# Two waits behind the last conditionals, attention rows added behind the scatters, and the turn of tile 1 ahead of two table loads

## The chip, the core and the metric

One Trainium2 chip, one of its cores. The metric is the device time of one execution in microseconds (us); a kernel's time is the median of its runs. The engines are TensorE (PE; its weight loads are listed as PEld), VectorE (DVE), ScalarE (ACT), GpSimd (POOL) and SyncE (SP, here only a DMA issuer).

## The reference

`x` is 4 x 1024 tokens of width 256. The output is `x + attn(xn) + ffn(xn)` with `xn` the layer-normed `x`.

```python
# attention: one softmax weight per token and head, applied as a causal convolution
z = softmax(einsum('bse,he->bsh', x, W_A) * SCALING, axis=1)
roll = z.transpose(0, 2, 1)[:, :, (i - j) % S] * (j <= i)
out = einsum('bhij,bjhd->bihd', roll, v) ;  out = out @ W_O.T + b_O
# feed-forward: 8 experts of 256 -> 1024 -> 256, two of them per token
for eid in range(e):
    w = sum(where(idx == eid, vals, 0), axis=-1)
    out = out + w[:, None] * (gelu(x_flat @ w1[eid].T) @ w2[eid].T)
```

The reference applies every expert to every token, with a weight of zero for all but two; the kernel computes those two only.

## The kernel before, in words

**Opening (to about 80 us).** The kernel normalizes x, writes it as a pair of bf16 halves, with the gate values, to a table in HBM (`xn_dram`), copies x to `out`, finds for each token its two experts and sorts the 8192 (token, expert) pairs into a list, `idt`, of tiles of 256 rows that have one expert each. How many tiles are used is known only on the chip (`used`, read from `tei`): at least `MAYBE` = 32, at most `NTILE` = 39, and 34 with these inputs. The softmax weights z go to HBM reversed; a Toeplitz table (`toeplitz`, L314 to L317, 1 MB) is read from them for each of the 32 attention units u (`NU`, four batches of eight blocks of rows).

**The main loop** is one body per tile n, written once for each engine (`tile(n, convs, projs)`), with the tiles from 32 on in nested conditionals (`for_tiles`, L266 to L279). Each engine runs its own program in order and meets the others at semaphores; that order is written out by hand:
- GpSimd: gather of the rows of tile n + 2 from the table into `xs[n % 2]` (`gather`, L390, two indirect DMAs), once DVE has read the gates of tile n and the turn of tile n has landed; then, in a tile that has it, `add_rows` (L424), which adds two finished blocks of attention rows to `out` by an accumulating DMA of 256 KB; then two indirect accumulating DMAs, the scatters (L411), that add the 256 rows of y to `out`. Since all of these read, change and write `out`, each waits until the earlier ones have landed (`acc_out`, with `acc_before(n)` the number of accumulates of the tiles ahead of n); only the two scatters of one tile may be in flight together.
- SyncE: per tile a load of a piece of the weights (`load_piece(n + 4)`, L311, 512 KB, into one staging buffer from n = 0 on), the Toeplitz table for two convolutions ahead (`reload`, once the convolution that used its buffer is done), and `x_turn(n + 2)` (L325), two transposing DMAs that turn the gathered rows for TensorE, once gather n + 2 has landed and TensorE has read the buffer.
- TensorE: first matmul of the expert in four quarters (L724, 48 matmuls), the attention convolution of a unit (L643, L646) and its output projection (L697, L706), then the second matmul in two halves m (L749 to L751). The fourth quarter uses the PSUM bank of the first, and so waits for that quarter's gelu (`gelu_done`). The half m of tile n waits for y of tile n - 1 to be read out of its bank.
- ScalarE: the gelu of each quarter twice, once in f32 and once in bf16 (L548, L549), then its part of attention, then `split_hi` (L482), the bf16 upper half of the weight piece that SyncE loaded, for which it waits.
- DVE: the lower half of each gelu (L987), rows of attention with the bias (L971, into a ring `at` of four blocks), `split_lo` (L957), the lower half of the weight piece, then y of both halves (L1004), which wait for `acc_before(n)` accumulates, then the gates of tile n + 1.

Which unit comes in which tile is set by `conv_at` and `proj_at`. Of the projected units every second one, odd u, brings an `add_rows` for its pair: in tile 4, in the even tiles 6 to 26, and in each of tiles 27 to 30, which project two units. Tiles 31 to 33 have no attention work.

**The places that the change touches.** At the end of a tile from n = 31 on GpSimd waits for all its accumulates. SyncE's `x_turn` runs two tiles ahead, for tiles 34 and 35 too when tiles 32 and 33 are used, and from tile 32 on waits for each turn to land. At the start of the loop SyncE issues turn 0, then the loads of W_O and b_O, then the tables of units 2 and 3 (L351, L352), then turn 1.

Of the kernel before, what the change touches and what calls it, by code (L numbers as in the profile page):

```python
# [22 lines left out]
NJ = S // P  # L23
# [4 lines left out]
NTILE = (2 * TOK) // TS + NE - 1  # L28
# [32 lines left out]
def build(nc, x, wlz, wvT, woT, b_o, w1T, w2T, const_f, const_b, const_h, zeros, out):  # L61
# [7 lines left out]
    with ExitStack() as ctx:  # L69
# [174 lines left out]
        def acc_before(n):  # L244

            return 2 * n + sum(u % 2 for m in range(n) for u in proj_at(m))
# [6 lines left out]
        def proj_at(n):  # L253
# [5 lines left out]
            u = LATE + 2 * (n - late)  # L259
            return [u, u + 1] if u < NU else []  # L260

        def out_place(u):

            return u % 2 if u >= LATE else 0

        def for_tiles(eng, run):  # L266


            def units(n):
                run(n, [divmod(u, NJ) for u in conv_at(n)], [divmod(u, NJ) for u in proj_at(n)])  # L270

            for n in range(MAYBE):
                units(n)
            eng.wait_ge(tiles_done, 1)
            used = eng.value_load(tei[0:1, NTILE:NTILE + 1], min_val=2 * TOK // TS, max_val=NTILE)
            with ExitStack() as nest:
                for n in range(MAYBE, NTILE):
                    nest.enter_context(eng.If(used > n))
                    units(n)  # L279

        block = ctx.enter_context(nc.Block())

        @block.sync
        def _(sp):
# [34 lines left out]
            def x_turn(n):  # L319

                sp.wait_ge(g_in[n % 2], 32 * (n // 2) + 32)
                if n > 1:
                    sp.wait_ge(g1_done, 4 * (n - 1))
                for m in range(2):
                    sp.dma_start(xT[:, n % 2, :, :, m * P:(m + 1) * P].rearrange("p l k n -> p (l k) n"),  # L325
                                 xs[:, n % 2, m, 0:2 * D].bitcast(BF16), transpose=True).then_inc(xT_in[n % 2], 16)
                if n >= MAYBE:

                    sp.wait_ge(xT_in[n % 2], 32 * (n // 2) + 32)

            sp.wait_ge(order_done, 1)
            for c in range(PRE):
# [7 lines left out]
                toeplitz(u)  # L340
            load_piece(PRE)
            sp.wait_ge(list_done, 1)
            x_turn(0)
            sp.dma_start(wo[:, :, :], woT.rearrange("(k p) n -> p k n", p=P)).then_inc(wo_in, 16)
            sp.dma_start(bo[:, :], b_o.partition_broadcast(P)).then_inc(wo_in, 16)
            def reload(u):
                if u + 2 < NU:
                    sp.wait_ge(conv_done, u + 1)
                    toeplitz(u + 2)

            for u in range(PC):  # L351
                reload(u)  # L352
            x_turn(1)
            for n in range(MAYBE):
                if 0 < n and n + PRE < NPIECE:
                    load_piece(n + PRE)
                for u in conv_at(n):
                    reload(u)
                x_turn(n + 2)
            sp.wait_ge(tiles_done, 1)  # L360
            used = sp.value_load(tei[0:1, NTILE:NTILE + 1], min_val=2 * TOK // TS, max_val=NTILE)
            with ExitStack() as nest:
                for n in range(MAYBE, NTILE - 2):
                    nest.enter_context(sp.If(used > n))
                    x_turn(n + 2)

        @block.gpsimd
        def _(pool):
# [24 lines left out]
                    ).then_inc(g_in[n % 2], 16)  # L393

            def tile(n, convs, projs):
                ahead = acc_before(n)
                if n + 2 < NTILE:
                    pool.wait_ge(gate_done, n + 1)
                    pool.wait_ge(xT_in[n % 2], 32 * (n // 2) + 32)
                    gather(n + 2)  # L400
                if projs and projs[-1][1] % 2 == 1:
                    add_rows(*projs[-1], ahead)
                    ahead = ahead + 1
                for m in range(2):

                    pool.wait_ge(y_done, 2 * n + m + 1)
                    if n == 0:
                        pool.wait_ge(x_out, 16 * B)
                    if m == 0 and n > 0:
                        pool.wait_ge(acc_out, 16 * ahead)  # L410
                    nc.gpsimd.indirect_dma_start(  # L411
                        out=out[:, :], out_offset=bass.IndirectOffsetOnAxis(
                            ap=idt[:, 2 * n + m:2 * n + m + 1], axis=0),
                        in_=y[:, m, :], in_offset=None, compute_op=ALU.add,
                    ).then_inc(acc_out, 16)
                if n >= MAYBE - 1:
                    pool.wait_ge(acc_out, 16 * acc_before(n + 1))

            def add_rows(b, j, ahead):

                pool.wait_ge(at_done, NJ * b + j + 1)
                pool.wait_ge(acc_out, 16 * ahead)
                k = (j - 1) % 4
                nc.gpsimd.dma_start(out_pair[(NJ // 2) * b + j // 2], at[:, k:k + 2, :],  # L424
                                    accum_op=ALU.add).then_inc(acc_out, 16)
# [8 lines left out]
            pool.wait_ge(list_done, 1)  # L434
            gather(0)
            gather(1)
            for_tiles(pool, tile)

        @block.scalar
        def _(a):  # L440
# [323 lines left out]
        def _(v):  # L764
# [202 lines left out]

            def rows(b, j):

                v.wait_ge(wo_done, NJ * b + j + 1)  # L970
                nc.vector.tensor_tensor(at[:, j % 4, :], ps_o[out_place(NJ * b + j)], bo[:, :],  # L971
                                        ALU.add).then_inc(at_done, 1)

# [8 lines left out]
            def tile(n, convs, projs):  # L982
                for q in range(4):
                    if q == 2 and len(convs) == 2:
                        conv_sum(NJ * convs[0][0] + convs[0][1], *convs[0])
                    v.wait_ge(gelu_done, 4 * n + q + 1)
                    nc.vector.tensor_tensor(gl[:, 2 * q:2 * q + 2, :].rearrange("p c n -> p (c n)"),  # L987
                                            act[:, q % 2, :],
                                            gh[:, 2 * q:2 * q + 2, :].rearrange("p c n -> p (c n)"),
                                            ALU.subtract).then_inc(glo_done, 1)  # L990
                more = n + 1 < NTILE
                if n == 4:
                    v.wait_ge(wo_in, 32)
                if projs and convs:
                    rows(*projs[0])
                if convs:
                    conv_sum(NJ * convs[-1][0] + convs[-1][1], *convs[-1])
                if n + PRE < NPIECE:
                    split_lo(n, *divmod(n + PRE, 4))
                for m in range(2):  # L1000
                    v.wait_ge(g2_done, 2 * n + m + 1)
                    if n > 0:
                        v.wait_ge(acc_out, 16 * acc_before(n))
                    nc.vector.tensor_scalar(y[:, m, :], ps_y[m], gate[:, m:m + 1], None,  # L1004
                                            ALU.mult).then_inc(y_done, 1)
                    if m == 0:
                        for p in projs[1:] if convs else projs:
                            rows(*p)
                if more:
                    gates(n + 1)  # L1010
# [63 lines left out]
```

## Time and profile before

| | |
|---|---|
| runs of before | 541.96, 542.06, 544.56 us, median 542.06 |
| profiled execution | 542.03 us, of which the span 540.2 us |
| TensorE busy | 517.8 us, 96% of the span |
| DVE / ScalarE / GpSimd busy | 47% / 46% / 47% |
| DMA packets | 98.10 MB; SyncE's queue 49.6%, GpSimd's 29.5% of 16 engines' time |

The span is the stretch from the first to the last recorded event; some 1.8 us of the time lie around it. Engine times are those in which the profiler saw an instruction at work; a DMA-issuing instruction on SyncE's queue (SPq) shows when it was issued, not how long its data took. Matmuls overlap, so "busy" means that TensorE never waited, not that it was at its peak.

### The profile page before, as it was taken

The page shows a single profiled execution, that of the slowest core. Times are in us where ns is not written, and L with a number is a line of the kernel's source. Part 1 is how long each engine was busy: PE and PEld are TensorE (multiplying, and loading weights), DVE is VectorE, ACT ScalarE, POOL GpSimd, SP SyncE. Part 2 cuts the span into 40 slices and gives each one's busy share as a digit, 9 for nine tenths or more (in the row PEclk, how much of TensorE's full clock was granted, in tenths as well). Part 3 has the DMA queues.
Part 4 walks back from the last instruction along what each step waited for, and adds up shares of the span by engine and source line. Part 5 has one row for each costly group of instructions (what it writes and reads, how often), then busy time and mean ns, then how long its engine had stood idle before and what let it go on. Part 6 is the DMA issues. An engine that isn't in the chain of part 4 may idle for free.

```text
span 540.2 us, 13739 instructions
## 1 busy us (share of the span) xinstructions
PE 517.8 (96%) x4974; PEld 461.4 (85%) x4974; DVE 254.2 (47%) x523; ACT 248.5 (46%) x462; POOL 253.5 (47%) x237
## 2 busy tenths in 40 slices
PE   8999798999999999999999999999999999999990
PEld 7987676999889999999999999999999998888880
DVE  5849864444443444444544354444444544333330
ACT  4956464444443444453544444444444444444430
POOL 3999033233344453534353545454434544454633
PEclk9999799999999999999999999999999999999996
DMA  9794669899977777888989888988777676455663
GB/s 288 264 343 135 207 228 246 229 260 242 243 125 176 191 200 178 193 195 201 205 201 168 191 185 214 196 185 182 191 181 189 135 139 116 71 78 90 76 71 60
DMA packets 95136, 98.10 MB, mean 182 GB/s; under 512 B 43600, under 2 KB 74192, under 8 KB 94992
## 3 DMA queue, kind: packets, MB, share of 16 engines
q1 hardware_dynamic: 77088, 70.01, 49.6%
q0 software_dynamic: 17984, 27.18, 29.5%
q8 instruction: 48, 0.79, 0.6%
q14 instruction: 16, 0.13, 0.1%
HBM read 69.99 MB, written 22.45 MB: 171 GB/s over the span
## 4 chain that ended last, share of the span: by engine, by line
PE 77%; DMA 10%; DVE 5%; issue 4%; POOL 2%; SPq 1%; POOLq 0%; ACT 0%; DVEq 0%
PE bank L724 26%; PE bank L749 9%; PE bank L750 9%; PE bank L751 9%; PE bank L643 6%; DMA out<-y,list 5%; PE bank L706 5%; DMA out<-attn_rows 4%; PE bank L646 3%; PE bank L582 3%; PE bank L595 3%; PE bank L655 2%; DMA xT_split<-x_sorted 2%; PE bank L573 1%; PE bank L697 1%
## 5 line engine op out<-in xcount | busy, mean ns | idle before, releaser
L411 POOL DMA_INDIRECT out<-y,list x68 | 111.0, 1632 | 184.8 <-DMA out<-attn_rows 89.3
L724 PE MATMUL bank<-xT_split,w1s 128*128 128x256 bf16 x1632 | 184.4, 273 | 2.4 <-DMA xT_split<-x_sorted 2.4
L724 PEld LDWEIGHTS bank<-xT_split,w1s 128*128 x1632 | 159.1, 98 | 21.3 <-issue 2.8
L548 ACT ACTIVATE gelu<-bank 128x512 f32<-128x512 f32 x136 | 81.2, 597 | 173.3 <-PE bank L724 171.8
L749 PE MATMUL bank<-w2s,gelu_hi 128*128 x544 | 148.2, 272 | 0.0
L751 PE MATMUL bank<-w2s,gelu_lo 128*128 x544 | 148.3, 273 | 0.0
L750 PE MATMUL bank<-w2s,gelu_hi 128*128 x544 | 148.3, 273 | 0.0
L987 DVE TENSOR_TENSOR gelu_lo<-gelu,gelu_hi 128x512 bf16<-128x512 f32 x136 | 94.1, 694 | 99.0 <-ACT gelu_hi L549 96.9
L390 POOL DMA_INDIRECT x_sorted<-xn_table,list x72 | 77.3, 1073 | 52.2 <-issue 26.4
L549 ACT ACTIVATE gelu_hi<-bank 128x512 bf16<-128x512 f32 x136 | 80.5, 592 | 0.0
L1004 DVE TENSOR_SCALAR y<-bank,gate 128x256 f32<-128x256 f32 x68 | 31.3, 481 | 74.5 <-DMA out<-y,list 51.0
L750 PEld LDWEIGHTS bank<-w2s,gelu_hi 128*128 128x128 bf16 x544 | 53.2, 98 | 9.0
L749 PEld LDWEIGHTS bank<-w2s,gelu_hi 128*128 128x128 bf16 x544 | 53.3, 98 | 7.5 <-issue 1.1
L751 PEld LDWEIGHTS bank<-w2s,gelu_lo 128*128 128x128 bf16 x544 | 53.2, 98 | 6.1
L643 PE MATMUL bank<-v_split,toeplitz 128*128 128x256 bf16 (+7 forms) x384 | 41.3, 225 | 1.0 <-DVE attn_conv L978 1.0
L646 PE MATMUL bank<-v_split,toeplitz 128*128 128x128 bf16 (+7 forms) x384 | 39.2, 195 | 0.0
L424 POOL DMA_DIRECT2D out<-attn_rows x16 | 21.6, 1352 | 32.3 <-DVE attn_rows L971 25.4
L643 PEld LDWEIGHTS bank<-v_split,toeplitz 128*128 128x128 bf16 x384 | 32.9, 98 | 2.6 <-issue 1.8
L706 PE MATMUL bank<-w_o,attn_outT 128*128 128x256 f32 x128 | 34.1, 394 | 0.0
L646 PEld LDWEIGHTS bank<-v_split,toeplitz 128*128 128x128 bf16 x384 | 32.3, 97 | 0.3
L595 PE MATMUL bank<-w_v,xnT 128*128 128x256 f32 x128 | 32.4, 399 | 0.0
L957 DVE TENSOR_TENSOR w1s<-w_stage,w1s 128x1024 bf16<-128x1024 f32 x16 | 19.5, 1226 | 23.0 <-ACT w1s L482 23.0
(124 smaller groups left out, 482.8 us busy)
## 6 DMA issues: line engine op xcount, KB each, us to landing
toeplitz<-z_reversed SPq DMA_DIRECT2D x32, 1024.0 KB, 7.5
w_stage<-w1T SPq DMA_DIRECT2D x16, 512.0 KB, 4.3
w_stage<-w2T SPq DMA_DIRECT2D x16, 512.0 KB, 5.2
x_normed<-x SPq DMA_DIRECT2D x8, 512.0 KB, 7.3
xn_table<-x_halves SPq DMA_DIRECT2D x8, 512.0 KB, 4.4
out<-attn_rows POOLq DMA_DIRECT2D x16, 256.0 KB
x_sorted<-xn_table,list POOLq DMA_INDIRECT x72, 5.4
xT_split<-x_sorted SPq DMA_TRANSPOSE x72
```

The costliest lines, as they stand in the source:

```text
L390: nc.gpsimd.indirect_dma_start(out=xs[:, n % 2, m, :], out_offset=None, in_=xn_dram[:, :], in_offset=bass.IndirectOffsetOnAxis(ap=idt[:, 2 ...
L411: nc.gpsimd.indirect_dma_start(out=out[:, :], out_offset=bass.IndirectOffsetOnAxis(ap=idt[:, 2 * n + m:2 * n + m + 1], axis=0), in_=y[:, m ...
L548: nc.scalar.activation(act[:, q % 2, :], ps_h[q][:, :], ACT.Gelu)
L549: nc.scalar.activation(gh[:, 2 * q:2 * q + 2, :].rearrange("p c n -> p (c n)"), ps_h[q][:, :], ACT.Gelu).then_inc(gelu_done, 1)
L643: nc.tensor.matmul(ps_c[:, :, k:NJ, c], tz[:, j % 2, h, 0, t], v[:, :, HG * j + h, 0:NJ - k, :].rearrange("p l j d -> p l (j d)"), start=( ...
L646: ins = nc.tensor.matmul(ps_c[:, 0, k:NJ, c], tz[:, j % 2, h, 1, t], v[:, 0, HG * j + h, 0:NJ - k, :], start=False, stop=(k == NJ - 1), sk ...
L706: ins = nc.tensor.matmul(ps_o[o], aoT[:, o, c, :], wo[:, c, :], start=(c == 0), stop=(c == KD - 1))
L724: ins = nc.tensor.matmul(o, w1s[:, e, wl, k, c * P:(c + 1) * P], xT[:, n % 2, xl, k, :], start=(k == 0 and wl + xl == 0), stop=(k == KD - ...
L749: nc.tensor.matmul(ps_y[m], hi, w2s[:, e, c, D:2 * D], start=(c == 0), stop=False)
L750: nc.tensor.matmul(ps_y[m], hi, w2s[:, e, c, 0:D], start=False, stop=False)
L751: ins = nc.tensor.matmul(ps_y[m], lo, w2s[:, e, c, 0:D], start=False, stop=(c == KH - 1))
L987: nc.vector.tensor_tensor(gl[:, 2 * q:2 * q + 2, :].rearrange("p c n -> p (c n)"), act[:, q % 2, :], gh[:, 2 * q:2 * q + 2, :].rearrange(" ...
```

## The change

It has three parts. First, on SyncE, the loads of W_O and b_O come ahead of turn 0, and turn 1 comes directly behind turn 0, ahead of the tables of units 2 and 3. Second, the waits for the last accumulates (GpSimd) move from the end of each tile to a function `landed(n)`, which is called inside each conditional but behind all conditionals nested in it; GpSimd also waits there for gathers that nobody uses. SyncE turns tile n in the conditional of tile n rather than n + 2, and no more waits for a turn to land. Third, on GpSimd `add_rows` comes behind the two scatters of its tile and waits for them to land; y waits for the scatters of the tile ahead of it only, and `rows` for the addition of the blocks that it overwrites.

```diff
-        def for_tiles(eng, run):
+        def added_in(u):
+            return next(n for n in range(MAYBE) if u // 2 * 2 + 1 in proj_at(n))
+        def for_tiles(eng, run, landed=None):
...
                     nest.enter_context(eng.If(used > n))
                     units(n)
+                    if landed is not None:
+                        nest.callback(landed, n)
+            if landed is not None:
+                landed(MAYBE - 1)
...
-                if n >= MAYBE:
-                    sp.wait_ge(xT_in[n % 2], 32 * (n // 2) + 32)
...
             sp.wait_ge(list_done, 1)
-            x_turn(0)
             sp.dma_start(wo[:, :, :], ...)
             sp.dma_start(bo[:, :], ...)
+            for n in range(2):
+                x_turn(n)
...
             for u in range(PC):
                 reload(u)
-            x_turn(1)
             for n in range(MAYBE):
...
-                x_turn(n + 2)
+                if n + 2 < MAYBE:
+                    x_turn(n + 2)
...
-                for n in range(MAYBE, NTILE - 2):
+                for n in range(MAYBE, NTILE):
                     nest.enter_context(sp.If(used > n))
-                    x_turn(n + 2)
+                    x_turn(n)
...
             def tile(n, convs, projs):
-                ahead = acc_before(n)
...
                     gather(n + 2)
-                if projs and projs[-1][1] % 2 == 1:
-                    add_rows(*projs[-1], ahead)
-                    ahead = ahead + 1
                 for m in range(2):
                     pool.wait_ge(y_done, 2 * n + m + 1)
...
                     if m == 0 and n > 0:
-                        pool.wait_ge(acc_out, 16 * ahead)
+                        pool.wait_ge(acc_out, 16 * acc_before(n))
                     nc.gpsimd.indirect_dma_start(...).then_inc(acc_out, 16)
-                if n >= MAYBE - 1:
-                    pool.wait_ge(acc_out, 16 * acc_before(n + 1))
+                if projs and projs[-1][1] % 2 == 1:
+                    add_rows(n, *projs[-1])
+            def landed(n):
+                pool.wait_ge(acc_out, 16 * acc_before(n + 1))
+                if n == MAYBE - 1:
+                    pool.wait_ge(g_in[(n + 1) % 2], 32 * ((n + 1) // 2) + 32)
+                if n + 2 < NTILE:
+                    pool.wait_ge(g_in[n % 2], 32 * (n // 2) + 64)
-            def add_rows(b, j, ahead):
+            def add_rows(n, b, j):
                 pool.wait_ge(at_done, NJ * b + j + 1)
-                pool.wait_ge(acc_out, 16 * ahead)
+                pool.wait_ge(acc_out, 16 * (acc_before(n) + 2))
...
-            for_tiles(pool, tile)
+            for_tiles(pool, tile, landed)
...
             def rows(b, j):
-                v.wait_ge(wo_done, NJ * b + j + 1)
+                u = NJ * b + j
+                v.wait_ge(wo_done, u + 1)
+                if u >= 4:
+                    v.wait_ge(acc_out, 16 * acc_before(added_in(u - 4) + 1))
...
                     if n > 0:
-                        v.wait_ge(acc_out, 16 * acc_before(n))
+                        v.wait_ge(acc_out, 16 * (acc_before(n - 1) + 2))
```

## Rows read from the trace of the kernel before

**Rows 1.** Stretch, length, busy us of PE, PEld, DVE, ACT, POOL; clock, DMA share, GB/s

```profile
150.00:440.00 290.00, 290.00 (x2934) 261.42 (x2933) 130.91 (x241) 132.02 (x241) 133.90 (x100) 1.00 0.84 184
```

**Rows 2.** Waits of TensorE: waited for, us in total, times, longest us

```profile
PE bank L724 <- DMA xT_split<-x_sorted: 2.4, 2, 2.2
```

**Rows 3.** Timeline of SyncE's queue, 77 to 94 us: start, us, what

```profile
77.18 2.63 SPq L325 DMA_TRANSPOSE xT_split<-x_sorted  x2
...
80.99 0.98 SPq L317 DMA_DIRECT2D toeplitz<-z_reversed  x2
82.01 11.24 SPq L325 DMA_TRANSPOSE xT_split<-x_sorted  x4
```

**Rows 4.** TensorE's timeline at tiles 0 and 1: in brackets idle before, releaser

```profile
81.15 5.41 PE L724 MATMUL bank<-xT_split,w1s 128*128 128x256 bf16 x48 [0.21 <-DMA xT_split<-x_sorted]
94.22 2.79 PE L724 MATMUL bank<-xT_split,w1s 128*128 128x256 bf16 x24 [2.24 <-DMA xT_split<-x_sorted]
```

**Rows 5.** Chain of waits (start us, us, what) at the starts of tiles 23, 25

```profile
391.22 5.24 PE bank L724 x48
...
417.75 5.24 PE bank L724 x48
```

**Rows 6.** Timeline of GpSimd, tiles 22 to 24

```profile
384.82 1.11 POOL L390 DMA_INDIRECT x_sorted<-xn_table,list  x1 [0.30 <-issue]
...
387.88 1.35 POOL L424 DMA_DIRECT2D out<-attn_rows  x1 [0.66 <-DMA out<-y,list]
396.76 1.77 POOL L411 DMA_INDIRECT out<-y,list  x1 [7.53 <-issue]
398.83 1.57 POOL L411 DMA_INDIRECT out<-y,list  x1 [0.30 <-issue]
400.70 1.03 POOL L390 DMA_INDIRECT x_sorted<-xn_table,list  x1 [0.30 <-issue]
...
409.52 1.57 POOL L411 DMA_INDIRECT out<-y,list  x1 [0.30 <-issue]
...
414.66 1.35 POOL L424 DMA_DIRECT2D out<-attn_rows  x1 [0.91 <-DMA out<-y,list]
```

**Rows 7.** Timeline of SyncE's queue, tiles 23 and 24

```profile
393.27 2.52 SPq L325 DMA_TRANSPOSE xT_split<-x_sorted  x2
396.75 0.39 SPq L311 DMA_DIRECT2D w_stage<-w2T  x1
398.31 0.36 SPq L317 DMA_DIRECT2D toeplitz<-z_reversed  x1
407.25 3.58 SPq L325 DMA_TRANSPOSE xT_split<-x_sorted  x2
411.58 0.37 SPq L311 DMA_DIRECT2D w_stage<-w1T  x1
```

**Rows 8.** Timeline of ScalarE, splits of tiles 22 to 24, a gelu pair

```profile
388.75 1.06 ACT L482 ACTIVATE w2s<-w_stage 128x1024 bf16<-128x1024 f32 x1 [3.31 <-DMA w_stage<-w2T]
392.57 0.60 ACT L548 ACTIVATE gelu<-bank 128x512 f32<-128x512 f32 x1 [2.77 <-PE bank L724]
...
401.44 1.06 ACT L482 ACTIVATE w2s<-w_stage 128x1024 bf16<-128x1024 f32 x1 [2.73 <-DMA w_stage<-w2T]
...
416.70 1.06 ACT L482 ACTIVATE w1s<-w_stage 128x1024 bf16<-128x1024 f32 x1 [4.74 <-DMA w_stage<-w1T]
```

**Rows 9.** Timeline of DVE, y of tiles 22 and 23

```profile
390.98 0.87 DVE L1004 TENSOR_SCALAR y<-bank,gate 128x256 f32<-128x256 f32 x2
...
406.83 0.88 DVE L1004 TENSOR_SCALAR y<-bank,gate 128x256 f32<-128x256 f32 x2 [3.08 <-DMA out<-y,list]
```

**Rows 10.** The end: timelines of DVE and GpSimd

```profile
516.39 0.48 DVE L1004 TENSOR_SCALAR y<-bank,gate 128x256 f32<-128x256 f32 x1 [1.06 <-PE bank L751]
...
526.48 1.05 DVE L1004 TENSOR_SCALAR y<-bank,gate 128x256 f32<-128x256 f32 x2 [3.04 <-DMA out<-y,list]
...
531.80 1.58 POOL L411 DMA_INDIRECT out<-y,list  x1 [0.30 <-issue]
```

## The prediction, made before the changed kernel ran

> **What bounds the kernel now.** I read the table by stretches first. From 150 to 440 us TensorE is busy 290.00 of 290.00 us at a granted clock of 1.00 (the upper level, 2.4 GHz) [rows 1]. The page puts it at 96% of the span, the remainder being the opening, one gap and the end. So in the middle nothing can be gained, and anything that makes TensorE wait there is a loss. Then the list of TensorE's waits: the only one in the main loop is for a turned tile, 2.4 us in two waits, the longer 2.2 us [rows 2]. The queue of SyncE shows why: the turn of tile 1 goes out at 82.01, behind two Toeplitz tables of 1 MB at 80.99, and TensorE can use it only at 94.22, 12.2 us later and after 2.24 us of idle time, though the turn of tile 0, with nothing ahead of it, starts at 77.18 and TensorE uses it at 81.15 [rows 3, 4]. Last the end: TensorE is done at about 527, but the last scatter is issued at 531.80 and the span ends at 540.2 [rows 10].
>
> I call T the start of a tile on TensorE, e an even tile (one that adds attention rows, tiles 6 to 26) and o = e + 1. Tiles 23 to 25 take 417.75 - 391.22 = 26.53 us, 13.27 each [rows 5].
>
> **Part 1, turn of tile 1 ahead of the tables.** Turn 1 follows turn 0 at once (79.9, or when its gather has landed, at latest 82.0 as now) and needs some 4 us (77.18 to 81.15), so it lands by 84 to 86 instead of 94.2; TensorE is ready at 91.98. The 2.24 us go. What is late next: the first table moves from 80.99 to about 82.6 to 83.5; its convolution comes some 2.6 us into tile 1, after 94.5: that is eleven us of room for a 1 MB load, so it is hidden. But W_O and b_O (256 and 128 KB) move ahead of turn 0: their issue (between 79.81 and 80.99 now, [rows 3]) hides in SyncE's wait for gather 0, which ends at 77.18, their data share the DMA engines with gathers 0 and 1. TensorE waited 0.21 us for turn 0 [rows 4], so a delay there is paid in full: from 0 to 2.3 us (turn 1 took 12.2 us behind 2048 KB of tables, so 384 KB may be worth 12.2 x 384 / 2048). If they are through before gather 0 lands, nothing; they have 7 us, so I take 0.3. Part 1: -2.2 + 0.3 = **-1.9 us**, bounds -2.2 and +0.1.
>
> **Part 2, the end.** Now GpSimd waits at the end of tiles 31 and 32 until the accumulates have landed before it may ask for the next tile: y of tile 33 waits for the scatters of tile 32 to land, 3.04 us of idle DVE, and is written from 526.48; at the same moment GpSimd comes free, and asks for gather 35 first and only then issues the last two scatters, the second at 531.80 [rows 10]. With the waits behind the conditionals gather 35 goes out while tile 32's second scatter is in flight, and y of tile 33 is bound by TensorE: the second y of tile 32 is at 516.39, a tile without attention takes 10.6 us (5.24 for the 48 matmuls of L724 [rows 5], as much for the 48 of the second matmul, 0.1 of joints), so the second y of tile 33 comes at 527.0; with 0.48 for y and 0.28 to the scatter the last scatter goes at 527.8 instead of 531.80. The 8.4 us (to 540.2) from there to the end stay (the wait for the landing, and the close). The turns of tiles 34 and 35, which are never computed, go as well; the last of them shares the engines with the last scatters; I guess 0.1. Part 2: **-4.1 us**, bounds -3.5 (the scatter of tile 32 lands late and holds y by half a microsecond) and -4.6. The new waits on g_in are for gathers that landed long before.
>
> **Part 3, attention rows behind the scatters.** Accumulates stay one after the other, so their chain over two tiles is as long as before, and DVE's y waits for the scatters alone. The added wait in rows() is for an addition at least two tiles back: it has landed, since y of the tile before waited for later ones; 0.05 us on an engine busy 47%. The cost is what stands behind the waiting instruction. GpSimd now waits inside tile e for both scatters to land, then issues the addition, and **gather e+3 is behind it**; now it follows the scatters at once (398.83 to 400.70, 1.87 us, [rows 6]). On gather e+3 hangs the turn of e+3 on SyncE, and behind that in SyncE's order the load of weight piece e+6, which ScalarE must split at the end of tile e+2, ahead of that tile's y and of the next tile's gelus. That closes a loop over two tiles. Its links:
> - split to first y: 388.75 to 390.98, 2.23 us [rows 8, 9]
> - first y to second scatter: 406.83 to 409.52, 2.69 [rows 9, 6]
> - second scatter to addition: 409.52 to 414.66, 5.14, where no table is on its way. Beside a table (398.31) the landing took 398.83 to 406.83, 8.00, so with 0.8 to the issue 8.8 [rows 6, 7, 9]
> - addition to gather: 1.35 + 0.30 = 1.65 [rows 6]
> - gather to turn: 400.70 to 407.25, 6.55; 384.82 to 393.27, 8.45 [rows 6, 7]
> - turn to load of a piece: 3.48 (393.27 to 396.75) or 4.33 (407.25 to 411.58) [rows 7]
> - load to split: 4.69 (396.75 to 401.44) or 5.12 (411.58 to 416.70) [rows 7, 8]
>
> All low ends: 26.4 us; all high ends: 33.3; the tiles take 26.53. In the order of before the same loop has 1.87 in place of the 5.14 + 1.65, so 4.9 us less, 21.5 to 24.7, and fits. For the first passes I take the low 5.14 (the second scatter goes out at T of o + 2.5, before the table) and the middle of the last three links, 7.5, 3.9 and 4.9: 28.0, so each pass puts the split of an even tile **1.5 us later**.
>
> How much of it is covered: the split starts 10.2 to 12.2 us after T now (401.44 - 391.22 in tile 23, 416.70 - 404.49 in tile 24, which began 13.27 after tile 23); I take 10.5. TensorE needs the first gelu of the next tile before its fourth quarter of L724, 3.93 us in (three quarters of 5.24, [rows 5]), because they share a bank; split 1.06 and gelu pair 1.1 (two of 0.6, overlapping by 0.1, [rows 8]) have to come before it, so the split may start at 13.27 + 3.93 - 1.1 - 1.06 - 0.1 = 14.9 at the latest. Cover: 4.4 us, gone after three passes. The additions of tiles 6 to 24 feed the splits of 8 to 26, ten passes; seven are left in which TensorE pays. Per pass: by the low links nothing, by the first-pass value 1.5, and once the scatter has slid to where the table runs, 30.7 - 26.53 = 4.2 (8.8 for 5.14, but then the gather at its low 6.55: 2.23 + 2.69 + 8.8 + 1.65 + 6.55 + 3.9 + 4.9 = 30.7). TensorE's waiting thins the other transfers out, so I stay near the first value: 1.8 us. Part 3: 7 x 1.8 = **+12.5 us**, bounds 0 and 29.
>
> The DMA queue of GpSimd is one more link. The gather of 400.70 was turned at 407.25, 0.4 us after the scatter ahead of it had landed [rows 6, 7, 9]. The Trainium skill (DMA: Bandwidth & Descriptors, Two DMAs through the same engine are not ordered) says that within one queue of an engine descriptors start in order. By that rule, with which the trace agrees here, gather e+3 cannot land before the addition just ahead of it, 8.88 - 0.76 + 0.4 = 8.5 us after that one's issue (387.88 to 396.76) instead of the 8.2 of the low ends, and even the lowest loop is 26.7, over the period.
>
> **Sum.** The profiled execution took 542.03 us with a span of 540.2, the median of the runs is 542.06: the same. 542.03 - 1.9 - 4.1 + 12.5 = 548.5 us.
>
> **Rivals.**
> A, the forecast, the loop outgrows its cover: 548.5, of its own range 543 to 566 (bounds of part 3 against both gains). Chance 0.54. Against it stands that the scatters of tile e are freed earlier: in tile 22 first y 390.98, + 2.69 + 5.14 + 1.65 gives gather 25 at 400.46, against 400.70 now [rows 6, 9]. So the first pass costs nothing; but from then on each split sets the next one, where now the addition, tied to TensorE's pace, set it.
> B, the loop fits: transfers land quickly because they are spread more evenly, links near 26.4, and 4.4 us of cover are not used up in ten passes. Only the gains stay: 542.03 - 2.0 - 4.1 = 535.9. For it: the lowest links come from real rows and add to less than the period; in tiles 26 on, without tables, landings are short. Against it: all seven would have to be low at once. Chance 0.31.
> C, the loop slips late and eats about the gains, 4 to 7 us in TensorE: 539.5 to 544.7. Chance 0.09.
> D, the move of W_O delays turn 0 by half of its bound and y of tile 33 stays bound by the landing, while the reorder is neutral: 542.03 - 1.1 - 3.5 = 537.4. Speaks for it the DMA load of that stretch; against it 7 us of room. Chance 0.03.
> E, it doesn't do what it says: turn 1 still waits for gather 1 and its data queue up behind what SyncE has out, so the gap stays, and part 3 costs as in A: 548.5 + 2.2 = 550.7. Chance 0.03.
>
> **Numbers.** Likeliest A, 548.5. The range of 8 in 10 goes from B's 535.2 (both gains at their best bounds) to 565 (part 3 near its upper bound). About 0.5% (2.7 us) is what a measurement can tell from no change here. Faster: B and D, 0.34; same: C, 0.09; slower: A and E, 0.57.
>
> **What would show it.** Part 1: L724 of tile 1 starts at about 92 with no wait for xT_split. Part 2: no gather between the last scatter's y and its issue; from T of tile 33 to the end 20 us instead of 24. Part 3: gather e+3 behind the addition of attention rows on GpSimd, splits (L482) waiting longer for w_stage, starting 15 us and more after T in even tiles, and TensorE waiting in L724 for a gelu of ScalarE, every second tile, 10 to 15 us in all; tiles e to e+2 28 us apart. It is wrong if TensorE is still without waits from 100 to 440 us (then B), or if it waits for something else, y or xT.

## The result, and the profile after

The changed kernel takes 540.83 us (median of 20 runs, 536.43 to 553.58) against 543.73 us of the kernel before (20 runs, 541.24 to 546.29); the ratio is 0.9945, 95% interval 0.9919 to 0.9971. So it is faster by half a percent, where I had forecast 548.5 and slower. Its runs lie far apart: the lowest is near case B (535.9), while the profiled execution, 543.90, is above every median of before. That spread is the key to the rest. The ratios leave out runs over 1.5% above a kernel's fastest, so where a loss itself makes the runs spread, as in part 3 alone below, the median shows it and the ratio hides it.

First the table by stretches of the changed kernel, in the columns of [rows 1]:

```profile
85.00:94.00 9.00, 8.99 (x83) 7.86 (x81) 4.33 (x8) 3.99 (x7) 3.04 (x2) 1.00 0.85 255
150.00:280.00 130.00, 130.00 (x1319) 117.19 (x1317) 57.97 (x108) 59.22 (x109) 61.04 (x44) 1.00 0.80 180
280.00:440.00 160.00, 153.60 (x1533) 136.95 (x1531) 68.13 (x127) 67.54 (x126) 66.54 (x51) 1.00 0.78 177
```

The gap between tiles 0 and 1 is gone. TensorE is still full until 280 us, and from there to 440 us it stands for 6.4 us (160.00 - 153.60), at the same granted clock of 1.00. What it waits for in the whole span (columns of [rows 2]; of the 2.3 us for turns, 0.7 fall into the main loop):

```profile
PE bank L720 <- ACT attn_outT L552: 3.6, 4, 1.0
...
PE bank L738 <- DMA xT_split<-x_sorted: 2.3, 4, 1.2
PE bank L738 <- ACT gelu_hi L563: 2.1, 2, 1.9
```

Two of the three are waits for ScalarE, in the first matmul (L738, L724 before) and in the output projection (L720, L706 before). Neither wait for ScalarE was there before. Why ScalarE is late shows in its own waits, 51.9 and 51.1 us for pieces of weights (25.3 and 25.5 before):

```profile
ACT w2s L496 <- DMA w_stage<-w2T: 51.9, 11, 8.2
ACT w1s L496 <- DMA w_stage<-w1T: 51.1, 10, 10.0
```

**The loop, link by link.** The timelines of the changed kernel from the split of tile 22 to that of tile 24: ScalarE and DVE, GpSimd, SyncE's queue. They are read as [rows 6 to 9] were.

```profile
393.21 1.06 ACT L496 ACTIVATE w2s<-w_stage 128x1024 bf16<-128x1024 f32 x1 [8.19 <-DMA w_stage<-w2T]
...
395.44 0.87 DVE L1022 TENSOR_SCALAR y<-bank,gate 128x256 f32<-128x256 f32 x2
```

```profile
398.12 1.59 POOL L417 DMA_INDIRECT out<-y,list  x1 [0.30 <-issue]
407.75 1.31 POOL L438 DMA_DIRECT2D out<-attn_rows  x1 [8.04 <-issue]
409.37 1.07 POOL L400 DMA_INDIRECT x_sorted<-xn_table,list  x1 [0.30 <-issue]
```

```profile
398.71 0.36 SPq L328 DMA_DIRECT2D toeplitz<-z_reversed  x1
414.58 2.54 SPq L336 DMA_TRANSPOSE xT_split<-x_sorted  x2
418.11 0.37 SPq L322 DMA_DIRECT2D w_stage<-w1T  x1
```

```profile
423.57 1.06 ACT L496 ACTIVATE w1s<-w_stage 128x1024 bf16<-128x1024 f32 x1 [10.04 <-DMA w_stage<-w1T]
```

Split to y 2.23, y to second scatter 2.68, second scatter to addition 9.63 (a table goes out at 398.71, beside it), addition to gather 1.62, gather to turn 5.21, turn to piece 3.53, piece to split 5.46: 30.36 us in all, and tiles 24 to 26 are 30.36 us apart. In this pass the loop is what bounds the kernel.

**The starts of the tiles, and the end.** TensorE at tiles 0 and 1, and in the main loop at the starts of tiles 14 to 26, every second one (timeline rows, columns of [rows 4]):

```profile
80.95 1.26 PE L738 MATMUL bank<-xT_split,w1s 128*128 128x256 bf16 x10 [1.23 <-DMA xT_split<-x_sorted]
91.61 1.15 PE L738 MATMUL bank<-xT_split,w1s 128*128 128x256 bf16 x9
...
269.10 1.15 PE L738 MATMUL bank<-xT_split,w1s 128*128 128x256 bf16 x9
295.84 1.36 PE L738 MATMUL bank<-xT_split,w1s 128*128 128x256 bf16 x11
322.46 1.25 PE L738 MATMUL bank<-xT_split,w1s 128*128 128x256 bf16 x10
349.87 1.36 PE L738 MATMUL bank<-xT_split,w1s 128*128 128x256 bf16 x11
377.37 4.86 PE L738 MATMUL bank<-xT_split,w1s 128*128 128x256 bf16 x43
405.90 0.82 PE L738 MATMUL bank<-xT_split,w1s 128*128 128x256 bf16 x6
436.26 0.93 PE L738 MATMUL bank<-xT_split,w1s 128*128 128x256 bf16 x7
```

Tile 1 begins 10.66 us after tile 0 (13.07 before). The pairs of tiles take 26.74, 26.62, 27.41, 27.50, 28.53 and 30.36 us, so they exceed 26.53 by 0.2, 0.1, 0.9, 1.0, 2.0 and 3.8, 8.0 us together (the waits listed come to 6.4: each shows some 0.2 us less than its tile loses).

How a late split stops TensorE shows in tile 19, which began at 335.73 (ScalarE, DVE, ScalarE, TensorE):

```profile
337.18 1.06 ACT L496 ACTIVATE w2s<-w_stage 128x1024 bf16<-128x1024 f32 x1 [7.08 <-DMA w_stage<-w2T]
339.41 0.87 DVE L1022 TENSOR_SCALAR y<-bank,gate 128x256 f32<-128x256 f32 x2
341.27 0.60 ACT L562 ACTIVATE gelu<-bank 128x512 f32<-128x512 f32 x1 [1.09 <-DVE gelu_lo L1005]
343.66 1.13 PE L720 MATMUL bank<-w_o,attn_outT 128*128 128x256 f32 x4 [0.72 <-ACT attn_outT L552]
```

DVE works in order: after the split of tile 18 come its own half of the piece, then y of tile 18 at 339.41, and only then the lower half of tile 19's first gelu. ScalarE's third gelu waits for that, `attn_outT` comes behind the fourth, and the projection waits for `attn_outT`. Only in tiles 23 and 25, where the split is later still, does the first matmul wait as well (0.22 and 1.87 us for `gelu_hi`). At the end of the kernel the last scatter follows its y at once, with no gather in between (DVE and GpSimd):

```profile
522.14 1.04 PE L738 MATMUL bank<-xT_split,w1s 128*128 128x256 bf16 x8 [0.33 <-DMA xT_split<-x_sorted]
...
533.01 0.48 DVE L1022 TENSOR_SCALAR y<-bank,gate 128x256 f32<-128x256 f32 x1 [2.14 <-PE bank L765]
...
533.77 1.58 POOL L417 DMA_INDIRECT out<-y,list  x1 [0.99 <-DVE y L1022]
```

From the start of tile 33 (522.14) to the end of the span (542.1) it is 20.0 us, where before it was 24.0.

### The profile page after: what moved, and what is told of

The parts are those of the page before. It is cut to its first block, busy times and chain, and to the rows that moved or that the text cites. A ratio compares the mean times of both kernels' runs of the same rounds, so it can differ in the third digit from the quotient of the medians.

```text
span 542.1 us, 13764 instructions
## 1 busy us (share of the span) xinstructions
PE 518.2 (96%) x4974; PEld 460.3 (85%) x4974; DVE 252.0 (46%) x523; ACT 246.2 (45%) x462; POOL 255.2 (47%) x237
## 4 chain that ended last, share of the span: by engine, by line
DMA 41%; PE 22%; POOL 11%; issue 9%; SPq 8%; DVE 5%; ACT 2%; POOLq 0%; DVEq 0%
DMA out<-y,list 16%; DMA x_sorted<-xn_table,list 10%; DMA w_stage<-w2T 6%; SPq L336 6%; PE bank L738 6%; POOL out L417 5%; DMA w_stage<-w1T 4%; DMA out<-attn_rows 3%; POOL x_sorted L400 3%; POOL out L438 3%; PE bank L596 3%; PE bank L669 2%; PE bank L763 2%; PE bank L765 2%; PE bank L764 2%
## 5 line engine op out<-in xcount | busy, mean ns | idle before, releaser
L738 PE MATMUL bank<-xT_split,w1s 128*128 128x256 bf16 x1632 | 184.7, 273 | 4.4 <-DMA xT_split<-x_sorted 2.3
L417 POOL DMA_INDIRECT out<-y,list x68 | 112.2, 1650 | 154.2 <-DVE y L1022 118.9
L738 PEld LDWEIGHTS bank<-xT_split,w1s 128*128 x1632 | 158.7, 98 | 24.3 <-issue 5.8
L971 DVE TENSOR_TENSOR w2s<-w_stage,w2s 128x1024 bf16<-128x1024 f32 x16 | 19.5, 1222 | 48.1 <-ACT w2s L496 48.1
L496 ACT ACTIVATE w2s<-w_stage 128x1024 bf16<-128x1024 f32 x16 | 16.9, 1055 | 51.9 <-DMA w_stage<-w2T 51.9
L496 ACT ACTIVATE w1s<-w_stage 128x1024 bf16<-128x1024 f32 x16 | 16.9, 1055 | 51.1 <-DMA w_stage<-w1T 51.1
L720 PE MATMUL bank<-w_o,attn_outT 128*128 128x256 f32 x128 | 34.2, 395 | 3.6 <-ACT attn_outT L552 3.6
```

The costliest lines, as they stand in the source:

```text
L417: nc.gpsimd.indirect_dma_start(out=out[:, :], out_offset=bass.IndirectOffsetOnAxis(ap=idt[:, 2 * n + m:2 * n + m + 1], axis=0), in_=y[:, m ...
L738: ins = nc.tensor.matmul(o, w1s[:, e, wl, k, c * P:(c + 1) * P], xT[:, n % 2, xl, k, :], start=(k == 0 and wl + xl == 0), stop=(k == KD - ...
L971: nc.vector.tensor_tensor(lo, view(s), hi, ALU.subtract).then_inc(wlo_done, 1)
```

## The experiments

Each ran beside the kernel before on the same chip; the first four, the fifth to the eighth and the last three ran on three different chips, on which the kernel before had medians of 542.99, 542.90 and 543.00. The first four in the table are the parts of the change, alone and in a pair.

| kernel | median us (runs) | range | before | ratio, 95% interval |
|---|---|---|---|---|
| part 1 alone | 540.35 (12) | 538.5 to 542.0 | 542.99 | 0.9948, 0.9925 to 0.9971 |
| part 2 alone | 539.69 (12) | 537.0 to 542.7 | 542.99 | 0.9945, 0.9916 to 0.9973 |
| part 3 alone | 545.80 (12) | 539.0 to 551.8 | 542.99 | 0.9989, 0.9956 to 1.0021 |
| parts 1 and 2 | 536.07 (6) | 535.1 to 538.2 | 542.99 | 0.9881, 0.9850 to 0.9912 |
| changed kernel again | 541.44 (12) | 536.4 to 549.3 | 542.90 | 0.9957, 0.9926 to 0.9988 |

**Part 1 alone.**

```diff
-            x_turn(0)
             sp.dma_start(wo...); sp.dma_start(bo...)
+            x_turn(0)
+            x_turn(1)
...
-            x_turn(1)
```

> The kernel before with part 1 alone: W_O and b_O ahead of turn 0, turn 1 directly behind it, the tables after both. Theory (the three parts add up: two gains and a loss that comes from the attention rows behind the scatters): 2.2 to 2.6 us less than before, ratio 0.995 to 0.996, tile 1 begins 10.6 us after tile 0 instead of 13.1, no other wait of TensorE. Rival (the loss sits in the head, because everything later comes sooner than the transfers can follow): no gain or a loss, ratio 0.999 or more, with waits of TensorE later on.

Measured: -2.6 us by the medians, tile 1 10.66 us after tile 0. This is the theory's number. In its profiled execution TensorE also waited once later on, 1.4 us for ScalarE in the projection of tile 24, which began at 402.42. That isn't the loop: the split ahead of it came in good time (400.17), and what was late was y of tile 23, which waited for accumulates to land:

```profile
406.81 0.88 DVE L1004 TENSOR_SCALAR y<-bank,gate 128x256 f32<-128x256 f32 x2 [4.32 <-DMA out<-y,list]
```

**Part 2 alone.** The edits of `for_tiles`, `landed` and SyncE's conditionals.

> The kernel before with part 2 alone: the waits for accumulates behind the conditionals, turns of tiles 34 and 35 gone. Theory: 4.0 to 4.5 us less, ratio 0.992, the stretch from the start of tile 33 to the end 20 us instead of 24. Rival (the end is bound by the landing of scatters, part 2 needs part 3 to free y): 0 to 1.5 us less, ratio 0.997 to 1.000.

Measured: -3.3 us by the medians, less than the 4.0 to 4.5 expected, which the interval still holds (to -4.6); the start of tile 33 to the end is 20.4 us. The span ends at 537.9, and its last scatter, at 529.08, comes with no gather ahead of it (520.91 and 522.23 are the last gathers):

```profile
520.91 1.02 POOL L392 DMA_INDIRECT x_sorted<-xn_table,list  x1 [0.31 <-issue]
522.23 0.98 POOL L392 DMA_INDIRECT x_sorted<-xn_table,list  x1 [0.30 <-issue]
526.46 1.63 POOL L413 DMA_INDIRECT out<-y,list  x1 [3.25 <-DVE y L1012]
529.08 1.58 POOL L413 DMA_INDIRECT out<-y,list  x1 [0.99 <-DVE y L1012]
```

So the end needs nothing of part 3; the rival falls. This execution, which has the tables ahead of turn 1 as before, shows one thing more at tile 1 (timeline row; a stretch in the columns of [rows 1]):

```profile
93.89 4.35 PE L732 MATMUL bank<-xT_split,w1s 128*128 128x256 bf16 x24 [2.59 <-DMA xT_split<-x_sorted]
94.00:97.00 3.00, 3.00 (x15) 2.13 (x15) 0.00 (x0) 0.33 (x1) 2.00 (x2) 0.50 1.01 199
```

After 2.59 us of waiting for turn 1 the granted clock was 0.50, the lower of the two levels (1.2 GHz), and the 24 matmuls took 4.35 us instead of 2.79 [rows 4].

**Part 3 alone.** The edits of `tile`, `add_rows`, `rows` and of y's wait, with GpSimd's waits left at the end of the tiles.

> The kernel before with part 3 alone: attention rows added behind the scatters, with its waits in DVE. Theory: slower, by 3 to 9 us (ratio 1.005 to 1.017), with runs far apart from each other, splits in even tiles 13 to 17 us after the tile's start, and TensorE waiting from about tile 14 on. Rival (the loss of the changed kernel does not come from this part): within 1 us of before.

Measured: +2.8 us by the medians, just under the 3 to 9 expected, spread over 13 us. TensorE stood 4.3 us of 290 from 150 to 440 us, waiting for ScalarE's `attn_outT` (3.3 us in four waits) and gelu (1.1 in two):

```profile
150.00:440.00 290.00, 285.67 (x2871) 256.43 (x2870) 126.67 (x236) 126.69 (x235) 131.59 (x96) 1.00 0.81 179
```

**Parts 1 and 2 without part 3.**

> Parts 1 and 2 without part 3. Theory: the gains add, 6.3 to 7.0 us less than before, ratio 0.987 to 0.989, faster than the changed kernel by 3 to 4 us, TensorE without a wait from 100 to 440 us. Rival (part 3 is what brings the gain at the end, by freeing y): about 2.5 us less, ratio 0.995.

Measured: 536.07, -6.9 us. The gains add up (2.6 + 3.3 = 5.9 alone), and the changed kernel, at 540.83 and 541.44, is 4.8 to 5.4 us behind its own two other parts. TensorE missed 0.4 us from 280 to 440 (159.58 of 160.00), again behind a y that waited for accumulates (tile 16; the loop of part 3 isn't there). By the starts of its tiles the main loop lost 0.9 us in all.

**The gather ahead of the addition.** The changed kernel, with the addition moved to the next tile's program:

```diff
                     gather(n + 2)
+                if n > 0 and proj_at(n - 1) and proj_at(n - 1)[-1] % 2 == 1:
+                    add_rows(n - 1, *divmod(proj_at(n - 1)[-1], NJ))
                 for m in range(2):
...
-                if projs and projs[-1][1] % 2 == 1:
-                    add_rows(n, *projs[-1])
```

> The changed kernel with one move on GpSimd: the addition of tile e comes in tile o, behind the gather of e+3 and still ahead of the scatters of o. The accumulates keep their order and their waits. Theory (the loss comes from the gather standing behind the wait for the scatters to land): the loss goes, 536 to 537 us, ratio 0.987 to 0.989, splits back to 8 to 12 us after the tile's start, no waits of TensorE from 100 to 440 us. Rival (it is the chain of accumulates itself, or DVE's y, that is late): as the changed kernel, 539 to 543 us.

Measured: 535.62 (six runs, 535.09 to 536.92), ratio 0.9863 (0.9835 to 0.9891). The accumulates follow each other in the same order and wait for the same, only the gather no longer stands behind the addition. In GpSimd's timeline of tile 23 the gathers are at 392.72 and 394.39 and the addition behind them:

```profile
390.84 1.58 POOL L419 DMA_INDIRECT out<-y,list  x1 [1.00 <-DVE y L1022]
392.72 1.36 POOL L400 DMA_INDIRECT x_sorted<-xn_table,list  x1 [0.30 <-issue]
394.39 0.98 POOL L400 DMA_INDIRECT x_sorted<-xn_table,list  x1 [0.30 <-issue]
395.83 1.35 POOL L438 DMA_DIRECT2D out<-attn_rows  x1 [0.46 <-issue]
```

The rival (the chain of accumulates or y is late) falls. ScalarE's waits for pieces fall from 103 to 1.6 us, and TensorE has no wait from 150 to 440 us.

**The piece ahead of the turn.** The changed kernel, SyncE's order cut at another link:

```diff
-                if 0 < n and n + PRE < NPIECE:
-                    load_piece(n + PRE)
                 for u in conv_at(n):
                     reload(u)
+                if n + 1 + PRE < NPIECE:
+                    load_piece(n + 1 + PRE)
```

> The changed kernel with one move on SyncE: the load of the piece for the next tile's split comes ahead of the turn, so it no longer waits for the gather. The gather still stands behind the addition. Theory (the loop closes through the order turn, piece, split): splits come without a wait for their piece, about 7.5 us after the tile's start, and the loss goes, 536 to 538 us. Rival (the late turn itself stops TensorE, the piece is only a companion): waits for xT_split in L738 stay, 539 us or more.

Measured: 536.04 (six runs, 534.72 to 536.71), ratio 0.9872 (0.9845 to 0.9900). ScalarE has no wait for a piece left, and TensorE none for a turn in the main loop. Cut at either link, the loop's cost is gone.

**Small tables.** The changed kernel, with 32 KB of each table loaded instead of 1 MB from the third table on. It leaves out most of what attention reads, so its attention output is wrong.

```diff
+            def toeplitz_small(u):
+                src = bass.AP(src.tensor, src.offset, [[1, P], [NZ, 1], [1, P]])
+                sp.dma_start(tz[:, u % 2, 0:1, 0, 0:P]..., src).then_inc(T_in[u % 2], 16)
...
-                    toeplitz(u + 2)
+                    toeplitz_small(u + 2)
```

> The changed kernel with only 32 KB of each Toeplitz table from unit 2 on loaded, so that attention is computed from leftovers in the buffer; all waits stay. Theory (the second scatter lands in 4 to 5 us without a table beside it and in 8 with one, and that closes the loop above the period): second scatter to addition about 5 us in every even tile, loop under 26.5 us, no loss, 535 to 537 us. Rival (the landing is slow by itself, 7 us and more without tables): 539 us or more.

Measured: 535.66 (four runs, 535.62 to 536.01), no wait of TensorE in the main loop. Second scatter to addition is 5.56 us in tile 22:

```profile
389.77 1.58 POOL L423 DMA_INDIRECT out<-y,list  x1 [0.99 <-DVE y L1028]
395.33 1.31 POOL L444 DMA_DIRECT2D out<-attn_rows  x1 [3.97 <-issue]
396.95 1.07 POOL L406 DMA_INDIRECT x_sorted<-xn_table,list  x1 [0.30 <-issue]
```

It took 9.63 with the table beside it; here it is 4.3 to 6.0 in the ten passes. The tables are therefore the load that lengthens the loop. The pieces land faster without them too (medians 4.0 and 4.2 us against 4.8 and 5.4), so this doesn't say how much of the loss the scatter's link alone carries.

**The changed kernel again.**

> The changed kernel itself once more, beside the others. Theory: 537 to 544 us, with splits of even tiles drifting to 14 us and more after the tile's start in the profiled execution, and the time over 536 us equal to TensorE's waits. Rival (the spread of its runs is not from this loop): waits of TensorE under 1 us while the time is 539 or more.

Measured: 541.44 (12 runs, 536.42 to 549.25). In its profile (541.83 us) TensorE waited 4.0 us for `attn_outT`, 0.5 for a gelu, and its six pairs of tiles from 14 to 26 exceeded 26.53 by 0.5, 1.4, 0, 0.7, 1.7 and 1.7, 6.0 us together, with splits of even tiles 13.5 to 15.5 us after the start. The theory holds; the rival doesn't.

**Order of W_O.** As part 1 alone, the two loads behind both turns.

> As part 1 alone, but W_O and b_O stay behind the turns: turn 0, turn 1, W_O, b_O, tables. Theory (W_O ahead of turn 0 costs 0 to 0.5 us, since it moves while the gathers are being issued): the same as part 1 alone within its interval, 540.0 to 541.0 us, ratio 0.994 to 0.996. Rival (it shares the DMA engines with gather 0 and delays turn 0): 1 to 2.3 us less than part 1 alone, 538 to 539.5.

Measured: 541.29 (12 runs), ratio 0.9970 (0.9948 to 0.9992), against 540.35 and 0.9948 for W_O ahead: no gain, and a loss of 0.9 us within the intervals (the two ran on different chips). TensorE's wait for turn 0 was 1.16 us here and 1.16 in part 2 alone, both with W_O behind, and 1.15 in part 1 alone with W_O ahead, so I take the place of W_O as worth nothing that can be told. The profiled execution lost 1.1 us in tile 32, behind a y that waited for accumulates; that has nothing to do with W_O.

**All gains, and the piece first.** Parts 1 (W_O behind) and 2, with the diff of the piece ahead of the turn.

> Parts 1 and 2 without part 3, W_O behind the turns, and the load of the next piece ahead of the turn on SyncE: the version that should beat both kernels. Theory (nothing of the loop is left, and nothing else bounds the kernel): 535 to 536 us, ratio 0.986 to 0.988, no wait of ScalarE for a piece. Rival (the order of before had cover enough, so cutting the loop gives nothing over parts 1 and 2): the same as parts 1 and 2, 536.1, within 0.3 us.

Measured: 537.67 (six runs, 535.37 to 540.28), ratio 0.9892 (0.9854 to 0.9930). A miss: it should have been the best and is 1.6 us behind parts 1 and 2, though the intervals overlap. ScalarE waits for no piece, as expected, but the main loop lost 0.9 us in the profiled execution, as much as with parts 1 and 2 alone, and tile 32 another 1.0. The next kernel shows by what.

**Before, with the piece first.**

> The kernel before with the piece ahead of the turn and nothing else. Theory (in the order of before the loop is 4 to 5 us shorter and only now and then reaches TensorE): 0 to 1 us less than before, ratio 0.998 to 1.000, smaller spread of runs. Rival (the loop cost the kernel before something in most runs too, which its one profile did not show): 1.5 us or more less, ratio 0.997 or below.

Measured: 545.60 (12 runs), ratio 1.0043 (1.0014 to 1.0072): slower than before, which neither theory expected. SyncE's pieces are on time, but TensorE waits all the same, for `attn_outT` (1.5 us in three waits), and by the starts of the tiles the main loop lost 2.6 us, in tiles 10, 12, 18, 20 and 24. In tile 10, which began at 221.06, it goes DVE, ScalarE, TensorE:

```profile
224.72 0.88 DVE L1004 TENSOR_SCALAR y<-bank,gate 128x256 f32<-128x256 f32 x2 [6.70 <-DMA out<-y,list]
...
226.59 0.60 ACT L548 ACTIVATE gelu<-bank 128x512 f32<-128x512 f32 x1 [1.62 <-DVE gelu_lo L987]
...
228.98 1.13 PE L706 MATMUL bank<-w_o,attn_outT 128*128 128x256 f32 x4 [0.70 <-ACT attn_outT L538]
```

y of tile 9 waits until 224.72 for the scatters of tile 8, which waited for the addition; the rest is the chain of tile 19 above. In the order of before every second y waits for an addition plus two scatters. Moving the piece changed when the transfers meet; that these accumulates landed later because of it was not measured by itself. With part 3, y waits for the scatters alone, and the same edit gave no such wait.

**One number for both.** A late split and a late landing reach TensorE by the same y, and the loss goes by its start alone. Counted from the start of tile n, y of tile n - 1 began at 3.68 in tile 19 of the changed kernel, and that tile took 0.88 us longer than 13.26; 4.39 and 1.59 in tile 24 of part 1 alone; 3.33 and 0.54 in tile 16 of parts 1 and 2; 3.66 and 0.87 in tile 10 here. Each time the loss is what exceeds 2.8 us, and in tiles 7 to 25 of all thirteen profiled executions every y later than that brought its loss.

## Why the prediction was wrong

**Right: what bounds.** TensorE in the main loop, the gap at tile 1, the end. **Part 1, -1.9:** measured -2.6 by the medians. The 2.24 us went as said; the kernel before can lose more there than its one profile shows. Four profiled executions keep the old order at tile 1. In two of them (before, part 3 alone) TensorE waited 2.24 and 1.95 us for turn 1 and the clock stayed up; in the other two (part 2 alone, before with the piece first) it waited 2.59 and 2.71 us, the granted clock fell (0.50 from 94 to 97 us, 0.58 from 95 to 98), and tile 1 itself took 15.3 and 15.4 us instead of 13.8. Part 1 takes away both losses; the prediction had only the first. The 0.3 for W_O was not seen: TensorE's wait for turn 0 was 1.15 us with part 1 alone instead of 0.21, but it was 1.16 with part 2 alone too, where W_O stays behind. **Part 2, -4.1:** 24.0 to 20.0 us from tile 33 to the end, as computed; -3.3 by the medians of that part alone, and -4.3 on top of part 1 (540.35 to 536.07).

**Part 3, the mechanism: right.** The gather stands behind the addition, the turn behind the gather, the piece behind the turn, the split behind the piece, and TensorE loses time behind ScalarE in every second tile, from tile 15 on in the profiled execution. Undoing the order at either of two links, or thinning the tables, takes away the loss, and part 3 alone brings it.

**Part 3, the size: this is the step that failed.** The step reads "7 x 1.8 = +12.5 us"; measured are 4.8 to 5.4 us by the medians (changed kernel less parts 1 and 2), 8.0 in the profiled execution, and near nothing in the fastest runs. Since the two gains are 6.9 us, that turned the sign. In the profiled execution the eight passes from the split of tile 8 (202.20) to that of tile 24 (423.57) took 27.67 us on average, so the slip was 1.14 us per pass and not 1.5 to 1.8; 1.2 us of the 9.1 were still covered and 8.0 were paid. These terms were off:
- the link gather to turn. I took 7.5 us, between rows of 6.55 and 8.45. In the changed kernel the gather goes out after the wait for the scatters: 5.21 us in the loop above, 4.3 to 6.1 in the five passes ahead of it, 5.3 on average over the eight. There the table had gone out 10.7 us ahead of the gather, and no table took over 8.6 us to land. I had written the low 6.55 into the late pass only, and even that is too much.
- the link second scatter to addition, the other way: not 5.14 but 6.9 on average over the eight passes. It is 4.5 to 6.6 in the passes from tiles 8 to 16 and 7.8, 8.8 and 9.6 from tiles 18 to 22, as the scatter slides to where the table runs. (The row of 5.14 wasn't quite free of a table either: one went out at 412.00.) The two links nearly cancel.
- the cover, also to the bad side: not 4.4 but about 3.2 us. In this execution the splits of tiles 14 to 24 start 14.05 (283.15 - 269.10), 13.93, 14.72, 14.81, 15.84 and 17.67 us after their tiles, and the pairs are longer by 0.2, 0.1, 0.9, 1.0, 2.0 and 3.8: TensorE pays what exceeds 13.84, not 14.9 (and the starts of [rows 5] are 0.16 later than those of the timeline that I use here, 391.22 against 391.06). The profiles of the changed kernel again and of part 3 alone give the same 13.84. The first thing to stop is not the fourth quarter of the first matmul but the output projection, behind DVE's y.
- the number of passes that pay: six here, not seven. After the wait of tile 25 the split of tile 26 comes 13.83 us after its start, within the cover.
- the slide of 1.8 per pass was counted as a certainty. It is the difference of two numbers near 27, and the second scatter to addition alone ranges over 5 us from pass to pass; the ten passes take between 25.6 and 30.4 us. Between "fits" and "does not" the kernel comes out differently from run to run (8.0 us lost in one profiled execution, 6.0 in the other), and a sum of links from single rows can give the sign of such a slide but not its size.

**The link over GpSimd's queue.** With the gather directly behind the addition its turn came after the addition had landed. The scatter that waits for that addition is issued at 413.28, so it had landed by then, and the turn is at 414.58. In none of the ten passes of the changed kernel did the turn go out less than 0.6 us after that landing. The section that the prediction names (Trainium skill, DMA: Bandwidth & Descriptors, Two DMAs through the same engine are not ordered) says that descriptors start in order, not that they finish in order; the trace agrees with it, and that the gather did not land first is what these rows show. The price, "8.5 us after that one's issue", came from an addition beside a table. This one landed in some 5 us (407.75 to 412.5, the issue at 413.28 less 0.76: at the end of the kernel before, one landing let DVE go on at 526.48 and GpSimd 0.77 us later). Three of the ten additions took 7.1 to 8.3 us, all in tiles 6 to 12, and the others 4.3 to 5.6.

**Rivals.** B (0.31) is what a few runs come near. C (0.09), "the loop slips late and eats about the gains", is what happened: its 4 to 7 us in TensorE hold the 4.8 to 5.4 of the medians, and its 539.5 to 544.7 hold the 540.83. (From its own terms, 542.03 - 6.0 + 4 to 7, that range would be 540.0 to 543.0, and the lower end of A's 543 to 566 follows from no term of the sum: with a part 3 of nothing it would be 536.) C deserved far more than 0.09: a wait that closes a loop near the period costs more than nothing and less than its full excess.

**The version that beats both:** the changed kernel with the gather ahead of the addition, 535.62, 7.3 us under before (0.9863) and 5 to 6 under the change; the kernel with the piece first (536.04), and parts 1 and 2 alone (536.07), are not told apart from it.

## What to carry to other kernels

When an instruction with a long wait moves on an in-order queue, list what stands behind it, and follow each item through the other queues until it comes back: here GpSimd, SyncE, ScalarE, DVE and GpSimd again, over two tiles. Compare the sum of that loop with the period; if the two are near each other expect a spread between runs, a loss that starts only after some passes have used up the cover, and a mean between the cases. A wait whose item is needed by nobody soon (the addition) belongs behind those that others wait for (the gather). And look for what waits on a second engine that works in order: here it was neither the weights nor the bank that stopped TensorE first, but DVE's y, which held up DVE's next piece of work for the new tile.

## What the runs showed that I had not expected

- One kernel's time can spread over 13 us (the changed kernel again, 536.42 to 549.25 in 12 runs) while its nearest relative without the loop, the gather ahead of the addition, stays within 2 us (535.09 to 536.92 in six runs), on the same chip.
- A wait of 2.59 or 2.71 us at tile 1 was followed by the lower granted clock and tile 1 took 1.6 us longer; after waits of 2.24 and 1.95 us at the same place neither happened.
- Loading a piece about 9 us earlier (at 218.20, 2.9 us ahead of tile 10, which began at 221.06; in the kernel before at 224.75, 6.1 us into tile 10, which began at 218.63), off every wait of ScalarE, made the kernel before slower by 2.6 us (545.60 against 543.00).
- An addition of 256 KB landed in about 5 us where no table ran beside it and in 8.1 where one did ([rows 6], 387.88 to 396.76 less 0.76, a table having gone out at 385.05); a tile's second scatter in 4.8 and 8.9 (5.56 and 9.63 less 0.76).
